# Output steps of a mixture by halves of the batches, with split operands and a transposed sum; key blocks and integer cast issued elsewhere in GpSimd's order

**Profile.** One profiled execution on the slowest core, in us unless ns is written; L12 is line 12 of the kernel. 1 busy time (PEld: TensorE's weight loads), 2 busy tenths in 40 slices (PEclk: granted clock), 3 DMA queues, 4 the chain that ended last, 5 costly groups with the idle time before them and its releaser, 6 DMA issues.

```text
span 530.8 us, 7001 instructions
## 1 busy us (share of the span) xinstructions
PE 453.6 (85%) x2368; PEld 357.6 (67%) x2368; DVE 324.0 (61%) x825; ACT 242.2 (46%) x507; POOL 241.2 (45%) x196
## 2 busy tenths in 40 slices
PE   2776699999999879952998988879998989779887
PEld 1665568888778557741786767757785679646686
DVE  5677776554664287867343749776774700589963
ACT  1464555667666547510334341115543358335351
POOL 2396756778787533220677458134430000225330
PEclk9678699999999999965799998889996899989999
DMA  8500000000000190000000000020000000000001
GB/s 360 217 1 0 0 2 1 2 0 2 0 2 0 37 427 16 0 2 0 0 2 0 1 1 0 1 109 1 1 0 2 0 1 1 0 1 0 2 0 41
DMA packets 2195, 16.39 MB, mean 31 GB/s; under 512 B 368, under 2 KB 1008, under 8 KB 1264
## 3 DMA queue, kind: packets, MB, share of 16 engines
q1 hardware_dynamic: 2160, 15.94, 7.5%
HBM read 15.42 MB, written 0.52 MB: 30 GB/s over the span
## 4 chain that ended last, share of the span: by engine, by line
PE 44%; DVE 22%; POOL 19%; issue 10%; ACT 3%; DMA 1%; POOLq 0%; DVEq 0%; ACTq 0%
POOL rounded_scores L409 11%; POOL rounded_probsT L409 6%; PE banks L729 5%; PE banks L766 3%; PE banks L854 3%; PE banks L855 3%; PE banks L856 3%; DVE ln_h L1412 3%; PE banks L736 3%; DVE smax L1633 2%; DVE ln_stats L1396 2%; PE banks L912 2%; PE banks L955 2%; PE banks L963 2%; DVE in_first L1430 2%
## 5 line engine op out<-in xcount | busy, mean ns | idle before, releaser
L362 POOL TENSOR_TENSOR ln_rstd<-ln_var_eps,half_neg 128x2 f32<-128x2 f32 x32 | 22.6, 708 | 137.6 <-DVE ln_var_eps L1401 137.4
L1583 DVE TENSOR_TENSOR scores<-region,banks 128x512 f32<-128x512 f32 x64 | 43.8, 687 | 48.5 <-POOL rounded_scores L409 23.5
L409 POOL TENSOR_TENSOR rounded_scores<-scores,rounded_probsT 128x512 fp32r<-128x512 f32 x43 | 56.0, 1305 | 17.4 <-ACT rounded_probsT L1279 17.4
L1272 ACT ACTIVATE region<-banks 128x512 f32<-128x512 f32 x68 | 40.7, 598 | 37.7 <-PE banks L660 33.1
L1206 ACT ACTIVATE scores<-scores 128x512 f32<-128x512 f32 x48 | 30.3, 631 | 56.7 <-DVE scores L1634 33.9
L736 PEld LDWEIGHTS banks<-in_first,scores 128*128 128x128 f32 x192 | 23.4, 143 | 34.0 <-issue 14.2
L1279 ACT CAST rounded_probsT<-scores 128x512 fp32r<-128x512 f32 x64 | 39.3, 613 | 7.2 <-DVE scores L1583 6.6
L1430 DVE SCALAR_TENSOR_TENSOR in_first<-banks,tanh_gain,in_first 128x256 f32<-128x256 f32 x32 | 15.2, 475 | 41.2 <-PE banks L983 30.7
L1300 ACT CAST rounded_probsT<-scores 128x512 fp32r<-128x512 f32 x32 | 19.8, 620 | 43.1 <-PE banks L856 26.2
L736 PE MATMUL banks<-in_first,scores 128*128 128x128 f32 x192 | 29.8, 278 | 9.9 <-ACT scores L1206 5.5
L1735 DVE TENSOR_TENSOR scores<-banks,hT 128x512 f32<-128x512 f32 x32 | 21.7, 689 | 23.7 <-POOL rounded_scores L428 12.4
(11 more groups left out here) (291 smaller groups left out, 1225.7 us busy)
## 6 DMA issues: line engine op xcount, KB each, us to landing
in_moe0a<-p_moe0a SPq DMA_DIRECT2D x1, 2176.0 KB, 11.9
in_moe0b<-p_moe0b SPq DMA_DIRECT2D x1, 2176.0 KB, 16.7
w_high<-p_mixw SPq DMA_DIRECT2D x1, 2080.0 KB, 8.0
in_moe0a<-p_moe2a SPq DMA_DIRECT2D x1, 2048.0 KB, 13.1
in_moe0b<-p_moe2b SPq DMA_DIRECT2D x1, 2048.0 KB, 17.5
w_high<-p_gqa SPq DMA_DIRECT2D x1, 1408.0 KB, 5.7
in_first<-p_first SPq DMA_DIRECT2D x1, 1228.0 KB, 5.2
in_attn<-p_attn SPq DMA_DIRECT2D x1, 993.0 KB, 7.2
```

The source lines that it names most:

```text
L409: tt(Hlo[i % 3], mid[:, i % 2, :], Hhi[i % 3].bitcast(F32), ALU.subtract).then_inc(sig["h_lo"], 1)
L1272: A(H1[:, i % 2, :], PS[:, 6 + i % 2, :], ACT.Gelu_apprx_tanh).then_inc(sig["h1"], 1)
L1583: tt(Hg[:, i % 2, :], H1[:, i % 2, :], PS[:, 4 + i % 2, :], ALU.mult).then_inc(sig["hg"], 1)
```

**Timings so far.**

- median of 3 runs: 533.2 us
- all runs: 533.20, 533.12, 537.94 us
- profiled execution, its own time: 532.61 us
- its span: 530.8 us
- mean granted TensorE clock: 0.916 of full speed
- TensorE matmul busy: 453.6 us (85%)
- VectorE busy: 324.0 us (61%)
- ScalarE busy: 242.2 us (46%)
- GpSimd busy: 241.2 us (45%)
- ScalarE's rounding of one 128x512 product (L1300): mean 0.620 us
- VectorE's residual and layer-norm statistics of one batch (L1430, L1396, L1399, L1401, at 331 to 335 us): 0.48 + 0.49 + 0.25 + 0.17 us
- chain that ended last: PE 44%, DVE 22%, POOL 19%, issue 10%, ACT 3%, DMA 1%

**Task.**

```python
rw = gating(h, sim_matrix, gates)                       # (b, t, 16)
q = einsum('bte,bted->btd', rw, einsum('btc,ecd->bted', h, q_proj))   # D = 64; k and v likewise
scores = einsum('bqd,bkd->bqk', q, k) / 8, causal
attn = einsum('bqk,bkd->bqd', softmax(scores), v)
mixed = attn[:, :, None, :] * rw[..., None]             # (b, t, 16, 64)
out = einsum('bted,edc->btc', mixed, o_proj)            # x = x + tanh(g) * out
```

**Change tried.** The output steps become 16 more units of the same kind as the 32: one expert pair on a half of 512 tokens (batches 0 and 1, then 2 and 3), through the same two-buffer product ring, with a high part by ScalarE and a low part by GpSimd. Three rounded matmuls of 512 columns with the weights (split too, once) as the stationary operand add up the output with channels on partitions; ScalarE copies the sum of a half out, four TensorE transposes turn it back, and the residuals of the two batches follow. The key blocks of the next attention move between GpSimd's units 8, 11, 14 and 17, the weights' low part stands before its unit 4, and the integer cast before the mixture. In the next attention the residuals of batches 2 and 3 follow its first and second unit.

```diff
         kT = sb("kT", [P, 2, B * KEYS])
 
         w1place, w1hi = twice("w1_high", [P, E0 * HID0 + SH0])
-        kblk4 = w1place[:, 0:B * H * KEYS].rearrange("p (b n) -> p b n", b=B)
-        kblk = {2: sb("kblk2", [P, B, H * KEYS]), 4: kblk4}
+        kblk2 = sb("kblk2", [P, B, H * KEYS])
+        kblk = {2: kblk2, 4: kblk2}
         v18 = {2: sb("v18_2", [P, B, H * (D + 1)]), 4: sb("v18_4", [P, B, H * (D + 1)])}
         A6 = kblk[2]
-        VO6 = kblk4.rearrange("p b (k c) -> p b k c", c=C)
+        VO6 = w1place[:, 0:B * H * KEYS].rearrange("p (b k c) -> p b k c", b=B, c=C)
         kT6 = kT
...
         vT3 = qT
-        mixT = PT
+        o3hi, o3lo = att_r[:, 2 * B * T:], w2hi[:, spans(MIXW)[0]["o3"][0]:spans(MIXW)[0]["o3"][1]]
         qT3, at = carve(0, B, T)
...
-        TAIL3 = 4
+        PAIRS3 = E1 // 2
+        MIX3 = UNITS3 + 2 * PAIRS3
+        KBLK3 = [8, 11, 14, 17]
+        LN4 = [MIX3 - 1, MIX3]
+        OBANK3, OTBANK3 = [0, 2], [3, 2]
         SBANK3, TBANK3 = [1, 0, 1, 0, 3, 7, 3, 7], 6
         LBANK = 7
         GATES5 = 8
         POS1 = OPEN1 + 9
         SIM1 = 24
         LAG1 = 3
+        FIN3 = UNITS3 + PAIRS3 + LAG1 + 2
...
+        def tail3(i):
+
+            k = UNITS3 + 2 * (i - EARLY3)
+            return (k, k + 1) if i < NT else ()
+
         def bank7(n):
 
             return 6 + n % 2 if n < 2 * M3 else 2 + (n - 2 * M3) % 4
@@ -338,7 +348,7 @@
             for pk, (name, n) in LATER.items():
                 sp.dma_start(w(name)[:, 0:n], packed[pk]).then_inc(load[pk], 16)
 
-            sp.wait_ge(sig["mix_used"], B * E1 // 4)
+            sp.wait_ge(sig["xe_used"], MIX3)
             n = spans(GQA)[1]
             sp.dma_start(w2place[:, 0:n], packed["gqa"]).then_inc(load["gqa"], 16)
             for b in range(B):
...
@@ -414,12 +426,23 @@
             pool.wait_ge(sig["sim_ss"], 1)
             tt(siminv[:], simss[:], half_neg[:], ALU.pow).then_inc(sig["sim_pw"], 1)
 
+            cast_ints()
             pool.wait_ge(sig["w3_hi"], 1)
             tt(qkv3lo, w("qkv3"), qkv3hi.bitcast(F32), ALU.subtract).then_inc(sig["w3_lo"], 1)
             rsqrt(3)
             pool.wait_ge(sig["ss_set"], 1)
             tt(rn[:], ss[:], half_neg[:, 0:NT], ALU.pow).then_inc(sig["ss_pw"], 1)
-            for i in range(UNITS3):
+            for i in range(MIX3):
+                if i == 4:
+
+                    pool.wait_ge(sig["w3_hi"], 2)
+                    tt(o3lo, w("o3"), o3hi.bitcast(F32), ALU.subtract).then_inc(sig["w3_lo"], 1)
+                if i in KBLK3:
+
+                    pool.wait_ge(sig["sc_mm"], UNITS)
+                    key_block(4, KBLK3.index(i))
+                if i in LN4:
+                    rsqrt(4, [LN4.index(i)])
 
                 pool.wait_ge(sig["xe_hi"], i + 1)
 
@@ -427,10 +450,7 @@
                     pool.wait_ge(sig["xe_used"], i - 2)
                 tt(Hlo[i % 3], XE[:, i % 2, :], Hhi[i % 3].bitcast(F32), ALU.subtract).then_inc(sig["xe_lo"], 1)
 
-            pool.wait_ge(sig["xe_used"], UNITS3)
-            key_blocks(4)
-            cast_ints()
-            rsqrt(4)
+            rsqrt(4, [b for b in range(B) if b >= 2 or LN4[b] >= MIX3])
 
             for u in range(UNITS):
                 pool.wait_ge(sig["sc_max"], u + 1)
@@ -839,23 +859,10 @@
                 pe.wait_ge(sig["w3_lo"], 1)
                 for i in range(UNITS3 + LAG1):
                     if i < UNITS3:
...
                     if tile3(i, 0) is not None:
                         scores3(tile3(i, 0))
@@ -872,48 +879,69 @@
                         probs_transpose3(i - 2)
                     if EARLY3 <= i - 3:
                         attend3(i - 3)
-                    if i < EARLY3 + TAIL3:
-                        mix_step(2 * (i - EARLY3))
-                        mix_step(2 * (i - EARLY3) + 1)
-                for i in range(2 * TAIL3, B * E1 // 4 + 2):
-                    mix_step(i)
-
-            def mix_step(i):
-
-                n = E1 // 4
-                b = due(i, 11)
-                if b is not None:
-                    ln_T(4, b)
-                b = due(i, 13)
-                if b is not None:
-                    queries(4, b)
...
+                    for n in tail3(i):
+                        mix3(n)
+                for n in range(UNITS3 + PAIRS3, FIN3 + 7):
+                    mix3(n)
+                mixed3(1)
+
+            def unit3(i):
+                p, e = divmod(i, E1)
+
+                pe.wait_ge(sig["g3T_set"], 2) if i < 2 else pe.wait_ge(sig["xe_set"], i - 1)
+                mm(bank(4 + i % 2), rows32[:, e:e + 1].broadcast_to([P, P]), gT3[:, p * HALF:(p + 1) * HALF],
+                   start=True, stop=True).then_inc(sig["bc_mm"], 1)
+
+            def use3(v):
+                p, e = divmod(v, E1)
+                pe.wait_ge(sig["xe_lo"], v + 1)
+
+                for o, a in ((bank(2 + p), e * 3 * D1), (bank(6 + p), e * 3 * D1 + 2 * D1)):
+                    a = slice(a, a + P)
+                    mm(o, qkv3hi[:, a], Hhi[v % 3], start=(e == 0), stop=False)
+                    mm(o, qkv3hi[:, a], Hlo[v % 3], start=False, stop=False)
+                    m = mm(o, qkv3lo[:, a], Hhi[v % 3], start=False, stop=(e == E1 - 1))
+                m.then_inc(sig["xe_used"], 1)
+
+            def mix3(n):
+
+                if n < MIX3:
+                    p, k = divmod(n - UNITS3, PAIRS3)
+                    pe.wait_ge(sig["xe_set"], n - 1)
+                    mm(bank(4 + n % 2), pair16[:, k * P:(k + 1) * P], gT3[:, p * HALF:(p + 1) * HALF],
+                       start=True, stop=True).then_inc(sig["bc_mm"], 1)
+                v = n - LAG1
+                if UNITS3 <= v < MIX3:
+                    p, k = divmod(v - UNITS3, PAIRS3)
+                    pe.wait_ge(sig["xe_lo"], v + 1)
+                    if v == UNITS3:
+                        pe.wait_ge(sig["w3_lo"], 2)
+                        side_free(3, 0)
+                        side_free(3, 1)
+                    if p:
+
+                        pe.wait_ge(sig["a3_set"], B)
+                    o, a = bank(OBANK3[p]), slice(k * C, (k + 1) * C)
+                    mm(o, o3hi[:, a], Hhi[v % 3], start=(k == 0), stop=False)
+                    mm(o, o3hi[:, a], Hlo[v % 3], start=False, stop=False)
+                    mm(o, o3lo[:, a], Hhi[v % 3], start=False, stop=(k == PAIRS3 - 1)).then_inc(sig["xe_used"], 1)
+                if n == FIN3:
+                    mixed3(0)
+                for b in (0, 1):
+                    if n == FIN3 + 4 + b:
+                        ln_T(4, b)
+                    if n == FIN3 + 5 + b:
+                        queries(4, b)
+
+            def mixed3(p):
+
+                pe.wait_ge(sig["acc_evac"], 3 + p)
+                if p == 0:
+
+                    pe.wait_ge(sig["s3_sub"], NT)
+                for j in range(4):
+                    m = tr(bank(OTBANK3[p])[:, j * P:(j + 1) * P], accS[:, p, j * P:(j + 1) * P], ident)
+                m.then_inc(sig["o3T_mm"], 1)
...
@@ -1195,6 +1223,10 @@
 
                         act.wait_ge(load["mixw"], 16)
                         copy(qkv3hi, w("qkv3")).then_inc(sig["w3_hi"], 1)
+                    if s == 2 and i == STEPS24 - 1:
+
+                        act.wait_ge(sig["out_ready"], OUT[2] + B)
+                        copy(o3hi, w("o3")).then_inc(sig["w3_hi"], 1)
...
             A(lg[:], lg[:], ACT.Exp).then_inc(sig["l3_exp"], 1)
+
+            def high3(i):
+
+                act.wait_ge(sig["xe_set"], i + 1)
+                if i >= 3:
+                    act.wait_ge(sig["xe_used"], i - 2)
+                copy(Hhi[i % 3], XE[:, i % 2, :]).then_inc(sig["xe_hi"], 1)
+
+            def mixed3_out(p):
+                act.wait_ge(sig["xe_used"], UNITS3 + (p + 1) * PAIRS3)
+                copy(accS[:, p, :], PS[:, OBANK3[p], :]).then_inc(sig["acc_evac"], 1)
+
             for i in range(UNITS3 + LAG1 + 4):
                 if i < UNITS3:
-
-                    act.wait_ge(sig["xe_set"], i + 1)
-                    if i >= 3:
-                        act.wait_ge(sig["xe_used"], i - 2)
-                    copy(Hhi[i % 3], XE[:, i % 2, :]).then_inc(sig["xe_hi"], 1)
+                    high3(i)
                 p, k = divmod(i - E1, E1)
...
-                q_out(4, b)
+                for n in tail3(i):
+                    high3(n)
+            for n in range(UNITS3 + PAIRS3, MIX3):
+                high3(n)
+                if n == FIN3 - 1:
+                    mixed3_out(0)
+            ln_out(4, 0)
+            ln_out(4, 1)
+            q_out(4, 0)
+            mixed3_out(1)
+            q_out(4, 1)
...
@@ -1641,8 +1688,8 @@
                     if i < UNITS:
                         unit_front(s, i)
 
-                    if s == 4 and i == 0:
-                        residual(3, 3, ready=("mix_used", B * E1 // 4))
+                    if s == 4 and i in (0, 1):
+                        mixed3_in(2 + i)
                     if s == 4 and i in (1, 2):
```

(42 more changed lines are left out.)

**Predicted.** TensorE was taken to limit the 32 units and old output steps, a ring through VectorE, ScalarE and GpSimd the new ones; 3 + 6.5 + 2.7 - 2 = 10 us more gave 543 us, 8 times in 10 between 531 and 551.

**Outcome.** Slower: a run takes 4.7% more time than it did.

| | kernel before | changed kernel |
|---|---|---|
| median | 535.57 us (4 runs, 533.12 to 539.61) | 561.16 us (4 runs, 559.81 to 562.62) |
| span of the profiled execution | 530.8 us | 560.6 us |
| mean granted TensorE clock | 0.916 | 0.884 |
| GpSimd busy | 241.2 us | 262.7 us |
| ScalarE busy | 242.2 us | 253.8 us |

The ratio is 1.0471, with a 95% interval of 1.0384 to 1.0557. The forecast was 543 us; the time lies 10 us above its range. The medians in this document take in every execution, the ratios leave out those more than 1.5% above the fastest of their kernel.

What follows compares the result with a forecast made beforehand.

Steps and rivals of the forecast that it cites:

- TensorE's lighter work beside the causal attention: Output steps beside the causal attention: lighter TensorE steps may give back 2 us; the rest there is VectorE's and stays.
- Key blocks among the 32 units: Four key blocks of 1.87 us between GpSimd's units 8 and 17: partly hidden, stalling TensorE by 3 us.
- the ring of three low parts: Buffers in the 32 units, claimed to hide about 1.4 us of the key blocks beyond GpSimd's 3 us idle time.
- The integer cast: Cast on GpSimd, placed ahead of the mixture: moves to idle time and costs nothing.
- The last eight output steps and their tail: Output steps before the next attention: slower steps, tail, residual and norm start that attention some 6 to 7 us later.
- The step of 1.4 us: Each of the last eight output steps: VectorE, ScalarE and GpSimd in a ring of two, about 1.4 us instead of 1.13.
- one residual of 1.4 us: Batch 1's residual, 1.4 us, standing with its norm in VectorE's order before the last output step's product.
- The second residual at the start of the next attention: Start of next attention: GpSimd's first subtraction waits for two residuals and the second unit's two operations, 2.7 us more.

**Why the prediction was wrong.**

The change made the kernel 4.7% slower, 561.16 us against 535.57 us. The forecast said slower, and saw the largest cost in the output steps' way through ScalarE and GpSimd, but put the time at 543 us, between 531 and 551: it gave 10 us to a loss of 26 us in the medians and of 29.8 us in the profiled spans. What carried the time out of the range, by size, measured against forecast: a long stretch of lower TensorE clock, 7.9 us against nothing; the last output steps with their tail, 10.5 against 6 to 7 us; 3.2 us ahead of the mixture against nothing; TensorE's lighter work beside the causal attention, 0.2 us of loss against 2 us of gain; the key blocks, 4.6 against 3 us.

The main cause is the new form of the output steps, whose products now pass ScalarE and GpSimd before TensorE may use them. With the key blocks and the cast moved but the old output steps kept, the kernel took 1.0057 times the time before. From the first output step's product to the next attention's first subtraction that kernel needed 31.5 us, the changed one 47.8 us, and 45.9 us in a second profiled execution: 14.3 to 16.3 us that come with the new output steps, their residuals and the clock that TensorE was granted in them. 11 to 13 us went away, from the first output step to the next attention, when the subtractions of the low parts and their 16 matmuls were left out, and 4 us when the residuals, norms and roots of batches 0 and 1 were put behind the last product. A second part is TensorE's clock at the end of the next attention: 8 us in the profiled execution, and by the times (nine of ten at 558.5 us or more, the one at 551.97 us without it) in most executions of the changed kernel.

- **Key blocks among the 32 units, put at 3 us.** Measured 4.6 us. The mechanism was right: with the blocks moved to GpSimd's idle time behind the units, 3.7 us came back. The size was off because the sum let 4.4 of the blocks' 7.5 us be hidden, 3 us by idle time and 1.4 us by the ring of three low parts; the trace showed 1.07 us lost for each block of 1.9 us, 4.3 us for four, so that some 3.3 us were hidden. The low part of the output weights cost at most 0.9 us.
- **The integer cast, put at nothing.** Nothing of a cost is seen; moving it and the blocks away from VectorE's causal stretch (the causal attention of batches 2 and 3) was even worth 3.7 us with the old output steps. The forecast had not seen that gain: the trace before had it, in operations of 0.35 us that took up to 1.77 us beside GpSimd's.
- **The last eight output steps and their tail, put at 6 to 7 us.** Measured 5.1 us more in the steps and 5.4 us more behind them, 10.5 us. The step of 1.4 us was near (1.5 us with the residuals out of the way). What was too small was, first, the order on VectorE, which the forecast had named with one residual of 1.4 us: a residual, then a norm that waits for a reciprocal root that GpSimd runs behind a subtraction. The last product started 3.87 us after the one ahead of it, and 1.53 us after it with residuals, norms and roots behind, which gave back 4.0 us. Second, the tail of low part, matmul, copy and transposes took 5.4 us more than before, and 4.5 us more in a second profiled execution. Two things lie in it that the forecast did not have. The sum was complete at 364.01 us, but ScalarE began its copy 1.85 us later, behind the copies for batch 1's norm and query. And TensorE's granted clock was 0.64 on average in the tail both times, and 1.00 in the same stretch before. No run separates the two.
- **The second residual at the start of the next attention, put at 2.7 us.** From VectorE's first scores operation there to GpSimd's first subtraction, measured 6.26 - 3.56 = 2.7 us, in every kernel with the new steps (6.3 us in each, against 3.6 us). This step was right.
- **TensorE's lighter work beside the causal attention, put at 2 us of gain.** Measured 0.2 us of loss. This step failed, and by its reasoning: TensorE was busy 1.0 us less there (12.9 instead of 13.9 us), but VectorE was the limit (14.8 us instead of 14.6), held up by GpSimd. With GpSimd free of the blocks and the cast, and the old steps, the stretch took 13.3 us; the new subtractions made it 17.3 us again; without them it took 11.9 us. The eight TENSOR_SCALAR operations in it took 6.9 us before, 2.6 us with GpSimd free, and 7.6 us in the changed kernel. The Trainium skill, "SBUF — State Buffer", section "SBUF: two separate sides", says that VectorE and GpSimd share one pair of ports as an exclusive lock: a VectorE operation in a two-port mode and one of GpSimd's cannot hold it together, and the one that comes second waits. The traces agree with that rule, though they do not show an operation's mode: 128x256 took 0.35 us with GpSimd free, 0.73 to 1.44 us beside the subtractions.
- **TensorE's clock, not in the sum at all.** Two profiled executions of the changed kernel differ by 10.4 us, 560.6 and 550.2 us. 8.2 us of it lie in the end of the next attention, where one ran 16 matmuls in 3.44 us at a granted clock of 0.50, and the other in 1.91 us at 1.00, after 25 us of the same instructions at the same distances. Even the execution without this fall took 551.97 us, just above the forecast's range. The kernel with the blocks and the cast alone had the same stretch once, in an execution of 544.99 us, so it is not the output steps' own. With TensorE's two short waits before that place (0.25 and 0.16 us) filled with extra matmuls the median of six fell from 563.2 to 553.0 us. The Trainium skill, "TensorE: Matmul & The Clock Gate", section "A second HAM failure mode: psum-queue depth-cycling", describes short idles between groups of matmuls with which the clock goes up and down. No run here shows that these waits bring the fall: the same two stand in the kernel before, and in the second execution of the changed kernel, with the clock at 1.00 behind them. Between the first subtraction of that attention and its last scores the changed kernel took 1.0 us more, at a granted clock of 0.90 against 0.95.
- **3.2 us more ahead of the mixture.** They are no effect of the change that can be shown: 0.9 of them were there at 43 us, where both programs are the same, and the other kernels had 1.7 to 6.2 us. Another 1.6 us came at 192 to 220 us, where TensorE's granted clock fell to 0.50 for a time and this stretch took 27.17 us instead of 25.52; with the same place of the cast and the clock at 1.00 there (the kernel with the residuals behind) it took 25.53 us, so the cast is not its cause. The profiled execution of before (532.61 us) was shorter than all of that kernel's others, 533.12 to 539.61 us.

Open is why the clock falls in one execution and not in the other after 25 us of equal work, and why the changed kernel meets the fall oftener than the kernel before. Open is also how the rest of the output steps' cost divides: the clock at the end of the next attention is real but second (8 of 29.8 us), the order on VectorE and GpSimd is 4 us, and the ring, the tail, ScalarE's order in it and the lower clock in it were not taken apart.

**What to carry to other kernels.**

Before work is given to an engine with idle time, look at what runs on its neighbour in that very stretch: GpSimd's idle time beside VectorE's TENSOR_SCALAR operations was worth 3.7 us, and filling it with eight subtractions of 1.3 us took that away again, while TensorE's shorter matmuls returned nothing. A step that is limited by one engine's matmuls at 1.13 us gets no faster by fewer matmuls if it then has to pass three engines in a ring of two buffers; count the ring, the serial tail behind its last turn, and every wait that the loop's order puts in front of that turn. And compare spans by stretches of the same instructions: here one kernel's own executions differed by 10 us, as much as a whole part of the change.

**What the runs showed of the hardware that was not expected.**

- VectorE's TENSOR_SCALAR from SBUF to SBUF, 128x256 float32, took 0.354 us with GpSimd idle and 0.73 to 1.44 us, 1.03 us on average, beside GpSimd's float32 subtractions. The causal stretch's additions that read PSUM (0.41 us) and its TENSOR_REDUCE from SBUF, 128x256 (0.42 us), did not change beside them.
- TensorE's granted clock fell from 1.00 to 0.50 in the midst of a stretch in which it was busy 3.58 of 4 us, and stayed there through some 20 us in which TensorE was busy all the time (413 to 433 us); after the same work over the last 25 us it stayed at 1.00 in another execution of the same kernel.
